# Cross-attention and a routed feed-forward: raw context loaded in two layouts, key deviations stored and reloaded as rows

**Trace summary.** The page is one execution under the profiler, slowest core; times in us unless marked ns, Lnnn a source line. Parts: engine busy times, 40 slices in busy tenths (PEclk is TensorE's granted clock), DMA queues, the critical chain, the costliest instruction groups (busy, mean ns, idle before and its releaser), DMA issues.

```text
span 521.4 us, 13549 instructions
## 1 busy us (share of the span) xinstructions
PE 467.8 (90%) x3204; PEld 410.1 (79%) x3204; DVE 352.2 (68%) x1556; ACT 248.0 (48%) x821; POOL 325.4 (62%) x363
## 2 busy tenths in 40 slices
PE   1899889898888898887899999999999999999992
PEld 1677677776676776766789899998999999999891
DVE  4848777787778867656657766776666666662684
ACT  1445644555555654646245454554555545553220
POOL 6224746657467575647338888878888888886000
PEclk9999988899899998999999999999999999999997
DMA  7545765576565893369349999998888888885999
GB/s 238 171 146 178 230 205 162 206 209 224 183 206 173 286 312 116 98 199 332 121 111 185 192 185 181 185 156 138 140 138 136 137 135 139 138 125 62 344 348 314
DMA packets 80621, 97.53 MB, mean 187 GB/s; under 512 B 8689, under 2 KB 65298, under 8 KB 80546
## 3 DMA queue, kind: packets, MB, share of 16 engines
q1 hardware_dynamic: 60786, 70.79, 44.5%
q0 software_dynamic: 19472, 25.61, 28.7%
q10 hardware_dynamic: 288, 0.27, 0.2%
HBM read 54.91 MB, written 41.73 MB: 185 GB/s over the span
## 4 chain that ended last, share of the span: by engine, by line
PE 44%; DVE 20%; issue 11%; DVEq 5%; DMA 4%; SPq 4%; POOL 3%; ACT 1%; another core or an unknown queue 0%; POOLq 0%
PE bank L1184 10%; PE bank L1195 9%; DVE w1b L913 4%; DVEq L302 4%; PE bank L1173 2%; PE bank L1086 2%; DMA sum<-y_sb,token 2%; PE bank L1039 2%; PE bank L1085 2%; PE bank L1051 2%; DVE w_all L732 2%; PE bank L1040 2%; DMA w_all<-sum 2%; PE bank L1054 1%; SPq L449 1%
## 5 line engine op out<-in xcount | busy, mean ns | idle before, releaser
L557 POOL DMA_INDIRECT sum<-y_sb,token x105 | 170.8, 1626 | 48.1 <-issue 22.5
L643 ACT ACTIVATE up<-bank,b_all 128x128 f32<-128x128 f32 x260 | 81.5, 365 | 102.6 <-PE bank L1184 44.9
L1184 PE MATMUL bank<-xtt,w1b 128*128 128x128 f32 x840 | 111.4, 276 | 0.3 <-ACT xtt L669 0.3
L1195 PE MATMUL bank<-w_all,up 128*128 x420 | 108.8, 382 | 0.1
L1184 PEld LDWEIGHTS bank<-xtt,w1b 128*128 128x128 f32 x840 | 102.1, 192 | 1.0 <-ACT xtt L669 0.5
L921 DVE TENSOR_SCALAR y_sb<-bank,gate,inverse 128x256 f32<-128x256 f32 x105 | 57.1, 544 | 53.4 <-issue 24.0
L535 POOL DMA_INDIRECT expert_rows_in<-xt,slot x75 | 76.2, 1016 | 26.6 <-issue 19.9
L1195 PEld LDWEIGHTS bank<-w_all,up 128*128 128x128 f32 x420 | 71.7, 191 | 5.8 <-issue 0.3
L913 DVE COPY w1b<-w_all 128x512 f32 x105 | 49.5, 471 | 17.5 <-issue 7.5
L669 ACT ACTIVATE xtt<-bank 128x256 f32<-128x256 f32 x105 | 40.3, 384 | 38.8 <-issue 23.0
L1173 PE MATMUL bank<-ident,xt 128*128 128x128 f32 x210 | 40.1, 273 | 0.1
(11 more groups left out here) (180 smaller groups left out, 937.7 us busy)
## 6 DMA issues: line engine op xcount, KB each, us to landing
xt<-expert_rows_in SPq DMA_DIRECT2D x105, 132.0 KB
w_all<-in_w SPq DMA_DIRECT2D x47, 256.0 KB
w_all<-in_ctx SPq DMA_DIRECT2D x32, 288.0 KB
w_all<-sum SPq DMA_DIRECT2D x15, 384.0 KB, 6.9
sum<-pad_rows SPq DMA_DIRECT2D x1, 3328.0 KB
w_all<-in_x SPq DMA_DIRECT2D x25, 128.0 KB, 2.9
sum<-y_sb SPq DMA_DIRECT2D x25, 128.0 KB
sum<-xt SPq DMA_DIRECT2D x25, 128.0 KB
```

The costliest lines, as they stand in the source:

```text
L557: pool.indirect_dma_start(sums[s], bass.IndirectOffsetOnAxis(ap=token[sx][:, 0:1], axis=0), y_sb[sx][:, :], None, compute_op=ALU.add).then ...
L643: ins = act.activation(up[s][:, m * P:m * P + P], up_ps[s][:, m * P:m * P + P], ACT.Gelu, bias=b1_all[:, e, m:m + 1].rearrange("p o n -> p ...
L1184: mm = pe.matmul(up_ps[s][:, m * P:m * P + P], w[:, c * INTER + m * P:c * INTER + m * P + P], xtt[s][:, c * P:c * P + P], start=(c == 0), ...
L1195: mm = pe.matmul(down_ps[s], up[s][:, m * P:m * P + P], w, start=(m == 0), stop=(m == 1))
```

**Timings so far.**

| quantity | value |
|---|---|
| time, median of 3 runs | 527.91 us (527.21 to 528.36) |
| the profiled execution, its own time | 523.24 us |
| its span in the profile | 521.4 us |
| PE busy (TensorE, products) | 467.8 us, 90% |
| DVE busy (VectorE) | 352.2 us, 68% |
| ACT busy (ScalarE) | 248.0 us, 48% |
| POOL busy (GpSimd) | 325.4 us, 62% |
| moved by DMA | 97.53 MB, mean 187 GB/s |
| mean granted TensorE clock | 0.975 |

**Computes.**

```
x1 = layernorm(_layernorm(x), ln1_g, ln1_b);  x2 = layernorm(ctx, ln2_g, ln2_b)
q = x1 @ Wq + bq;  k = x2 @ Wk + bk;  v = x2 @ Wv + bv
attn = softmax(einsum('bqe,bke->bqk', q, k) * E**-0.5)
x = x + einsum('bqk,bke->bqe', attn, v) @ Wo + bo
h = _layernorm(x)
x = x + h + shared(h) + sum over the top 3 experts of gate_e * (gelu(h @ W1_e + B1_e) @ W2_e + B2_e)
```

**Modification.** The context is no longer normalised before it is used. It is loaded twice: as rows of keys (`c_sb`, now with one free column, in three groups of 120, 120 and 121 keys, six buffers) and already transposed by the host (`ct`, three buffers). The means are taken out of the folded weights at the start (`weights_with_bias`), so only the factor 1/deviation of each key is left. For the mix it is the scale of ScalarE's copy of the transposed probabilities; the sum of the probabilities comes from a column that GpSimd fills with the deviation. For the scores the factor is needed along the free axis: one product with the identity turns the three columns of 1/deviation into three rows, ScalarE copies them, SyncE stores them in memory (three packets of 120 numbers and one of one number), loads them back spread over 100 partitions (`rb`), and VectorE multiplies the scores by them in the pass that takes the maximum. The product with the key bias has a column of its own, number 361 of the scores, and is added to the maximum. The rank product moves behind the output projection in TensorE's order, and the schedule of the weight loads is another.

```
-D2B = D2 - P
-D2C = D2B + 1
-KT = [P, P, LK - 2 * P]
+H = D2 // 2
+D2C = H + 1
+KB = LK // 3
+KEYS = [KB, KB, LK - 2 * KB]
...
+    key_rows = nc.dram_tensor("key_rows", [B, LK], F32, kind="Internal").ap()
...
-        c_sb = [lend(2, P, 3 * D2).rearrange("p (t d) -> p t d", d=D2) for _ in range(SLOTS)]
         z1 = [lend(2, P, D1) for _ in range(2)]
-        zt0, zt1 = [lend(2, P, LK) for _ in range(2)], [lend(2, D2C, LK) for _ in range(2)]
-        z = [lend(2, P, 3 * (D2 + 1)).rearrange("p (t d) -> p t d", d=D2 + 1) for _ in range(SLOTS)]
+        ct = [lend(2, D2C, 2 * LK + 1) for _ in range(CTS)]
+        c_sb = {s: lend(2, P, 3 * (D2 + 1)).rearrange("p (t d) -> p t d", d=D2 + 1) for s in (2, 3, 4, 5, 0, 1)}
...
+        EARLY = [(w2_all, w2, e) for e in range(10)]
+        EARLY += [p for e in range(8) for p in ((w1_all, w1, e), (w2_all, w2, 10 + e))] + [(w1_all, w1, e) for e in range(8, EARLY1)]
+        EARLY_STEPS = 30
...
             def load_ctx(b):
-                if b >= SLOTS:
-                    sp.wait_ge(ctx_norm, b + 1 - SLOTS)
+                if b >= CS:
+                    sp.wait_ge(mix_made, b + 1 - CS)
                     alone(sp)
-                sp.dma_start(c_sb[b % SLOTS], ctx_t[b].rearrange("p (t d) -> p t d", d=D2)).then_inc(c_in[b % SLOTS], 16)
+                sp.dma_start(c_sb[b % CS], ctx_n[b].rearrange("p (t d) -> p t d", d=D2 + 1)).then_inc(c_in[b % CS], 16)
+
+            def load_ct(b):
+                if b >= CTS:
+                    sp.wait_ge(scores_made, b + 1 - CTS)
+                    alone(sp)
+                sp.dma_start(ct[b % CTS][0:H, 0:2 * LK], ctx_t[b]).then_inc(ct_in[b % CTS], 16)
+
+            def store_key_rows(b):
+                sp.wait_ge(krow_copied, b + 1)
+                alone(sp)
+                sp.dma_start(key_rows[b, 0:3 * KB].rearrange("(k p) -> k p", k=3), krow[b % 2][:, 0:KB]).then_inc(key_rows_out, 16)
+                sp.dma_start(key_rows[b:b + 1, 3 * KB:LK], krow[b % 2][2:3, KB:KEYS[2]]).then_inc(key_rows_out, 16)
+
+            def load_key_rows(b):
+                sp.wait_ge(key_rows_out, 32 * (b + 1))
+                if b >= CTS:
+                    sp.wait_ge(max_made, b + 1 - CTS)
+                alone(sp)
+                sp.dma_start(rb[b % CTS][:, :], key_rows[b].partition_broadcast(LQ)).then_inc(rb_in[b % CTS], 16)
...
+                if batch(i + 3) is not None:
+                    load_ctx(i + 3)
                 if starts(i + 4) is not None:
                     load_x(starts(i + 4))
+                if batch(i + 1) is not None:
+                    load_ct(i + 1)
+                if batch(i) is not None:
+                    load_key_rows(i)
+                if batch(i + 1) is not None:
+                    store_key_rows(i + 1)
...
-                if 1 <= i <= len(w1_order):
-                    e = w1_order[i - 1]
-                    sp.dma_start(w1_all[:, e, :], w1[e]).then_inc(expert_in, 16)
-                if 1 <= i <= len(w2_order):
-                    e = w2_order[i - 1]
-                    if i == 1:
-                        sp.wait_ge(folds_ready, 1)
-                        alone(sp)
-                    sp.dma_start(w2_all[:, e, :], w2[e]).then_inc(expert_in, 16)
+                for w_all, w, e in EARLY[len(EARLY) * (i - 1) // EARLY_STEPS:len(EARLY) * i // EARLY_STEPS] if 1 <= i <= EARLY_STEPS else []:
+                    sp.dma_start(w_all[:, e, :], w[e]).then_inc(expert_in, 16)
+                if i == 1:
+                    sp.wait_ge(folds_ready, 1)
+                    alone(sp)
...
-                    sp.wait_ge(ctx_norm, B)
-                    alone(sp)
-                    late2(18, 22)
                     sp.wait_ge(resid_made, 22)
                     alone(sp)
                     late1(25, 26)
                 if i == B + 1:
                     sp.wait_ge(scores_made, B)
                     sp.wait_ge(x_transposed, TILES)
+                    sp.wait_ge(mix_made, B - 3)
                     alone(sp)
-                    late2(22, 26)
+                    late2(18, 26)
...
-                    pool.tensor_tensor(rs[s][:, 0, :], mv[s][:, :, 1], eps_cols[:, :], ALU.add).then_inc(ctx_var, 1)
+                    if b >= RS:
+                        pool.wait_ge(probs_t_copied, b + 1 - RS)
+                        pool.wait_ge(krow_made, b + 1 - RS)
+                    pool.tensor_tensor(rs[r][:, 0, :], mv[s][:, :, 1], eps_cols[:, :], ALU.add).then_inc(ctx_var, 1)
                     pool.wait_ge(ctx_var, b + 1)
-                    pool.tensor_tensor(rs[s][:, 1, :], rs[s][:, 0, :], mhalf[:, :], ALU.pow).then_inc(ctx_rstd, 1)
+                    pool.tensor_tensor(rs[r][:, 1, :], rs[r][:, 0, :], mhalf[:, :], ALU.pow).then_inc(ctx_rstd, 1)
+                    pool.wait_ge(ctx_rstd, b + 1)
+                    pool.tensor_tensor(c_sb[b % CS][:, :, D2], rs[r][:, 0, 0:3], rs[r][:, 1, 0:3], ALU.mult).then_inc(ctx_std, 1)
...
-                    act.activation(probs_t[s][:, 0:2, :], probs_ps[:, 0:2 * LQ].rearrange("p (t q) -> p t q", q=LQ), ACT.Copy)
-                    act.activation(probs_t[s][0:KT[2], 2, :], probs_ps[0:KT[2], 2 * LQ:3 * LQ],
-                                   ACT.Copy).then_inc(probs_t_copied, 1)
+                    for k in range(3):
+                        ins = act.activation(probs_t[s][0:KEYS[k], k, :], probs_ps[0:KEYS[k], k * LQ:(k + 1) * LQ], ACT.Copy,
+                                             scale=rs[b % RS][0:KEYS[k], 1, k:k + 1])
+                    ins.then_inc(probs_t_copied, 1)
...
-                b = batch(i)
-                if b is not None:
-                    s = b % 2
-                    act.wait_ge(ctx_transposed, b + 1)
-                    if b >= 2:
-                        act.wait_ge(scores_made, b - 1)
-                    act.activation(zt0[s], zt_ps0[:, 0:LK], ACT.Copy)
-                    act.activation(zt1[s], zt_ps1[0:D2C, 0:LK], ACT.Copy).then_inc(ctx_t_copied, 1)
                 b = batch(i - 2)
                 if b is not None:
                     act.wait_ge(mix_made, b + 1)
-                    act.activation(tok[:, 0, of_batch(b)], mix_ps[:, 0:LQ], ACT.Copy)
-                    act.activation(tok[0:D2C, 1, of_batch(b)], mix_ps[0:D2C, LQ:2 * LQ], ACT.Copy).then_inc(mix_copied, 1)
+                    act.activation(tok[0:D2C, :, of_batch(b)], mix_ps[0:D2C, :].rearrange("p (c q) -> p c q", c=2),
+                                   ACT.Copy).then_inc(mix_copied, 1)
                 b = batch(i - 1)
                 if b is not None:
                     s = b % 2
                     act.wait_ge(rowmax_made, b + 1)
-                    if b >= 2:
-                        act.wait_ge(probs_transposed, b - 1)
-                    act.activation(probs[s], bank[s][0:LQ, 0:LK], ACT.Exp, bias=negmax[s][:, 0:1]).then_inc(probs_made, 1)
+                    act.activation(probs[s][:, 0:LK], probs[s][:, 0:LK], ACT.Exp, bias=negmax[s][:, 0:1]).then_inc(probs_made, 1)
...
+                b = batch(i + 1)
+                if b is not None:
+                    act.wait_ge(krow_made, b + 1)
+                    if b >= 2:
+                        act.wait_ge(key_rows_out, 32 * (b - 1))
+                    act.activation(krow[b % 2][:, :], krow_ps, ACT.Copy).then_inc(krow_copied, 1)
...
-                if met is not None:
-                    s, s4 = met % 2, met % SLOTS
-                    dve.wait_ge(ctx_rstd, met + 1)
-                    if met >= SLOTS:
-                        dve.wait_ge(mix_made, met + 1 - SLOTS)
-                    for k in range(3):
-                        ins = dve.tensor_scalar(z[s4][:, k, 0:D2], c_sb[s4][:, k, :], mv[s][:, k, 0:1],
-                                                rs[s][:, 1, k:k + 1], ALU.subtract, ALU.mult)
-                    ins.then_inc(ctx_norm, 1)
...
-                    dve.tensor_reduce(negmax[s][:, :], bank[s][0:LQ, 0:LK], AX.X, ALU.max, negate=True).then_inc(rowmax_made, 1)
+                    dve.wait_ge(rb_in[rated % CTS], (rated // CTS + 1) * 16)
+                    if rated >= 2:
+                        dve.wait_ge(probs_transposed, rated - 1)
+                    dve.tensor_tensor_reduce(probs[s][:, 0:LK], bank[s][0:LQ, 0:LK], rb[rated % CTS][:, :], 1.0, LOWEST, ALU.mult, ALU.max,
+                                             rowmax[s][:, 0:1]).then_inc(max_made, 1)
...
+                    dve.tensor_tensor(rowtop[s][:, :], rowmax[s][:, :], bank[s][0:LQ, LK:LK + 1], ALU.add).then_inc(top_made, 1)
...
+                    dve.tensor_tensor(negmax[s][:, :], bank[s][0:LQ, LK:LK + 1], rowtop[s][:, :], ALU.subtract).then_inc(rowmax_made, 1)
...
+            def weights_with_bias(w_aug, bias, k):
+
+                for c in range(2):
+                    ins = dve.tensor_tensor_reduce(bank[3 * k][:, c * D2:c * D2 + D2], w_aug[:, c, 0:D2], b2_row, 1.0, bias[:, c:c + 1], ALU.mult,
+                                             ALU.add, w_aug[:, c, D2:D2 + 1])
```

(119 more changed lines are left out.)

107 lines of the change are left out of this document (46 added, 61 removed).

**Forecast.** It took TensorE, in some steps VectorE's order, to set the first stage's step. 528 us less 19 (0.6 us a step over 32 batches) plus 6 given back made about 515 us, between 503 and 526 us.

**After the run.** The edit cost 1.6% of the run time.

| | before | after |
|---|---|---|
| time, median of 10 runs | 528.66 us | 538.92 us |
| ratio after to before | | 1.0161, 95% interval 1.0107 to 1.0214 |
| the profiled execution, its own time | 523.24 us | 543.04 us |
| its span | 521.4 us | 541.3 us |
| first scores product starts at | 18.8 us | 23.4 us |

The kernel became 1.6% slower. The profiled execution of after lies 4 us above its median, so the parts sized from it come out somewhat large. It loses 20.5 us up to the first expert product: 4.6 us before the first scores, 16.2 us between the first and the last scores, and nothing between these and the experts (33.4 us where it was 33.7 us) or behind. Of the 16.2 us, 9.8 us lie in one step, the 26th of 31 (15.96 us from one batch's scores to the next, where it was 6.18 us), and 6.4 us in the 30 others together.

The account below looks back on a forecast made before the run.

Parts of the forecast that it names:

- each microsecond taken from TensorE and VectorE shortens the step: First stage: TensorE, in some steps VectorE, sets the step; both paths shorten about equally, together 0.6 us a step, 19 us.
- the mask's wait: TensorE's wait ahead of the rank product, 0.38 us a step; half, 0.2 us, should go with the product moved.
- Late arrivals: Deviation rows going out and back within about one step of the first stage; 1 to 2 us more in all.
- The strongest way to the other side: Row's store queues behind bulk loads, spread rows late every step: 0.5 us beyond the saving, about 536 us; slower had 0.13.
- The start: Before the first step: some ten more operations on the weights, about 2 us given back.
- TensorE's own saving: First-stage step: six turning products go, 0.62 us, one for the deviation rows comes, 0.2 us; leaves 0.4 us.
- The normalisation that left VectorE: First stage, VectorE: 16.8 us in some 18.5 steps goes, 0.9 us a step; 0.5 us net of two small operations.
- The weights of four more experts behind the last scores: After the first stage's last scores: 1 MB more to load there, about 3 us given back.
- The traffic: First-stage DMA: 277 KB of turned context and 144 KB of spread rows more a step, 1.4 us; fits barely.
- The multiply in the pass of the maximum: VectorE in the first stage: multiplying the scores within the maximum's pass was taken to cost nothing.

Follow-up runs that it names:

- the run with both edits: The changed kernel with the third sum's fill stored in 26 pieces and six useless products put back in each step; 526.49 us, ratio 0.9927 to the kernel before.

**Why the prediction was wrong.**

It forecast 515 us, 2.5% less, and the kernel took 538.92 us, 1.6% more. The main cause of the measured outcome is that the work taken from TensorE came back as lower clock, 59 us at half clock in the stage where it was 21 us, with one long stall, 9.8 us, beside it and a start that came 4.6 us later. With the six products put back as useless work and the fill of the third sum stored in 26 pieces, all else of the change as it was, the ratio to the kernel before went from 1.0161 to 0.9927.

- **The step that failed: each microsecond taken from TensorE and VectorE shortens the step.** It took 0.4 us of TensorE's work and 0.2 us of the mask's wait off each step, 19 us in all, as if TensorE had set the step nearly without a gap; in the kernel before it was idle for 26 of 210 us. The 30 steps without the long stall took 6.4 us more, not 18 us less. In the trace of the changed kernel the wait for the mask did go, from 7.1 to 0.8 us in 120 us, but 7.0 us of waiting came up ahead of the router's product, for ScalarE's copy of the turned h, which was not ready sooner. Waits of about 1 us like these were followed by stretches at 1.2 GHz in seven of ten cases. Of the 59 us at half clock between the first and the last scores about 14 us begin in the long stall; the rest is some 24 us more than in the kernel before. Work done there takes double, so these cost up to 12 us. With six useless products a step put back (18.6 us of work) the time did not rise and the half clock shrank to 13 us. With four such products taken from each step of the kernel before but the first (two of the three groups of keys then stay those of the first batch), 13 us of work, that kernel gained only 0.56% (3 us), and its half clock grew from 21 to 47 us. The Trainium skill, "TensorE: Matmul & The Clock Gate", section "What's actually happening", says that a monitor sets the clock by how busy the engine has been recently, and that activity releases the throttle; the trace agrees: the mean granted clock of the stage goes with the products put in and taken out, 0.87 without the six, 0.97 with them. That the gap ahead of the router's product alone makes the clock fall is not shown: with the six products back it was as long, 8.8 us in ten waits where it had been 9.0 us in ten, and only one of six waits of about 1 us was followed by half clock.
- **The step that was missing: the bulk store.** Late arrivals were put at 1 to 2 us in all. The kernel fills a 3.3 MB sum in memory in step 24 from the same queue that now carries the deviation rows out and back within about a step. SyncE stood 8 us in its stores behind the fill, and the rows' load came after it; that step took 15.96 us, where in the kernel before it took 6.18 us and with the fill in 26 pieces no step was above 8.8 us. It is 9.8 us, and it came again in both other runs that kept fill and rows, with steps of 17.65 and 14.76 us; with the fill whole and the rows' trip left out it took 7.35 us. In the time it shows only where the six products are back as well: there the fill in pieces took the ratio from 1.0121 to 0.9927, about 10 us. The fill in pieces alone measured 1.0132, no different from the 1.0161 of the whole change within the noise. The strongest way to the other side had the right queue and the right load, but as a small delay in each step; it was one large delay in one step.
- **The start was mis-sized.** Put at 2 us, it measured 4.6 us: the folded weights were ready 2.5 us later, and the other 2.1 us are products at half clock ahead of the first scores. These 2.1 us are not clearly of the change. The kernel before, with only four products a step left out behind the first scores, had them too (first scores at 21.5 us), and the changed kernel without the rows' trip ran this part at full clock (first scores at 21.6 us).
- **TensorE's own saving was mis-sized.** Of a step at full clock 0.62 us of turning went and the mix of two halves of 97 rows took 1.04 instead of 1.17 us, but the rows' product took 0.31 us, not 0.2 us, and the first scores product 0.78 instead of 0.61 us: 0.27 us saved, not 0.4 us. The normalisation that left VectorE was counted as 16.8 us over 18.5 steps; its row holds 51 operations, three a step, so it was 17 steps and 1.0 us a step instead of 0.9 us, which changes nothing here.
- **The weights of four more experts behind the last scores cost nothing.** From the last scores to the first expert product there were 33.4 us after and 33.7 us before; 3 us had been charged.
- **The traffic was charged rightly.** The forecast was that the added loads fit barely, 5.5 us in a step of 5.9 us. The DMA share rose from 0.62 to 0.78 in the stage, and the run with both edits moved 259 GB/s at a share of 0.85 and was 0.7% faster than the kernel before. The multiply in the pass of the maximum did cost next to nothing, 525 ns on average in place of a plain reduction of 522 ns, with 83 ns more to read the result out.

Not tried: whether the first scores product's 0.17 us comes from its 362 columns or from where they start in the buffer; whether the traffic alone, without the change on TensorE, costs something; and whether an order of all engines exists in which the clock stays up without useless work. Moving VectorE's last operation on the maximum and ScalarE's copy of h ahead only moved the gap to the next step's first products, and that kernel measured 2.6% over the one before, with the fill still in one piece.

**What to carry to other kernels.**

Before work is taken from TensorE, ask what the engine will do in the time that comes free: if the other engines are not ready sooner, read the granted clock of the stage at once, and put the engine's idle time and its half clock beside the saving. A test costs a few lines: put as many useless products back. If the time does not rise and the granted clock does, the clock had eaten the gain; if the clock stays as it was, the engine only had time to spare. And when a short round trip through memory is put on a queue, look for the largest transfer of that queue, whatever its place in the kernel, and cut it into pieces; prefetched loads had hidden it here. And before one run's late start is put down to a change, compare it with a run whose start was left alone.

**What the runs showed of the hardware.**

- Seven of ten waits of 0.9 to 1.2 us in TensorE's work, between 30 and 195 us of the changed kernel, were followed within 2 us by a stretch at half clock of about 3 to 7 us; with six more products of 0.1 us each in a step it was one of six. Such products raised the granted clock of the stage from 0.92 to 0.98 (the two runs with the fill in pieces).
- Up to about 29 us products took up to double their later durations while the granted clock was recorded as 1.00 (two first scores products 1.46 us at 23.5 us, 0.78 us at 31.4 us), so at the start the durations are the ones to read.
- SyncE was held 8.08 us in two small stores (128 KB each) that followed a store of 3.3 MB, while the DMA engines ran at about 350 GB/s; the kernel before had the same, 7.59 us.
- VectorE's pass that multiplies 100 x 361 numbers in PSUM by a buffer and takes the maximum took 525 ns, as the plain reduction of the same shape had (522 ns), and another 83 ns to read the maximum out.
